# A graph network's second layer norm: the factor applied to z instead of to h

**Trace summary.** One profiled execution on the slowest core, in us unless ns is written; L12 is line 12 of the kernel. 1 busy time (PEld: TensorE's weight loads), 2 busy tenths in 40 slices (PEclk: granted clock), 3 DMA queues, 4 the chain that ended last, 5 costly groups with the idle time before them and its releaser, 6 DMA issues.

```text
span 4249.9 us, 58472 instructions
## 1 busy us (share of the span) xinstructions
PE 2236.7 (53%) x12290; PEld 1811.9 (43%) x12291; DVE 3025.6 (71%) x9203; ACT 2174.1 (51%) x9095; POOL 3008.9 (71%) x3151
## 2 busy tenths in 40 slices
PE   4566666766787787879785333232232332332332
PEld 1344544555666576768665222222222222222221
DVE  8775556666677777888666877777777777777776
ACT  2768777786877786732652433333333333333332
POOL 5777777777777777777107777777777777777773
PEclk6565655565555655655897555555555555555555
DMA  8553333333444444545311222222222222222222
GB/s 232 160 148 100 89 84 78 92 86 86 93 100 93 97 105 97 112 100 115 79 34 29 38 36 36 36 36 36 36 36 36 36 36 36 35 36 36 35 36 80
DMA packets 726919, 308.40 MB, mean 73 GB/s; under 512 B 661869, under 2 KB 662029, under 8 KB 726480
## 3 DMA queue, kind: packets, MB, share of 16 engines
q1 hardware_dynamic: 612608, 160.26, 19.1%
q0 software_dynamic: 100032, 105.80, 12.0%
q10 hardware_dynamic: 13968, 39.17, 2.6%
HBM read 206.21 MB, written 98.73 MB: 72 GB/s over the span
## 4 chain that ended last, share of the span: by engine, by line
POOL 48%; issue 19%; PE 11%; ACT 7%; DVE 7%; DMA 6%; DVEq 1%; SPq 1%; POOLq 0%; ACTq 0%
POOL zg L661 32%; POOL sorted_dram L633 16%; PE half_banks L1014 4%; DMA z_sb<-sorted_dram 3%; ACT z_sb L725 2%; ACT ohp L741 2%; ACT ohj L743 2%; DMA sorted_dram<-ea_sb,idx 2%; DVE work L1400 2%; PE half_banks L1032 1%; PE half_banks L1181 1%; DVE oh_all L1310 1%; DVEq L1389 1%; ACT half_banks L860 1%; PE half_banks L1116 1%
## 5 line engine op out<-in xcount | busy, mean ns | idle before, releaser
L633 POOL DMA_INDIRECT sorted_dram<-ea_sb,idx x1563 | 1516.2, 970 | 501.8 <-issue 460.8
L661 POOL DMA_INDIRECT zg<-z_dram,idx x1563 | 1485.1, 950 | 524.3 <-issue 524.3
L1014 PE MATMUL half_banks<-z_sb,zg 128*128 128x65 f32 x4280 | 919.3, 393 | 415.7 <-DVE work L1400 380.5
L1014 PEld LDWEIGHTS half_banks<-z_sb,zg 128*128 128x128 f32 x4280 | 882.1, 305 | 573.9 <-DVE zg L1413 532.3
L860 ACT ACTIVATE half_banks<-half_banks,f_s 128x80 f32<-128x80 f32 x1568 | 358.5, 316 | 896.6 <-DVE half_banks L1786 896.6
L1195 PE MATMUL low_banks<-ident,f_max 80*128 80x80 f32 x196 | 77.5, 395 | 1126.1 <-DVE f_max L1842 1126.1
L741 ACT ACTIVATE ohp<-trow,zg 128x128 bf16<-128x128 f32 x1568 | 477.2, 386 | 270.2 <-PE low_banks L991 262.5
L725 ACT ACTIVATE z_sb<-z_sb 128x98 f32<-128x98 f32 x1560 | 417.5, 269 | 316.8 <-DVE z_sb L1328 316.7
L1201 PE MATMUL low_banks<-zg,work 128*80 128x68 f32 x3136 | 470.8, 345 | 198.3 <-ACT work L875 198.3
L1195 PEld LDWEIGHTS low_banks<-ident,f_max 80*128 80x128 f32 x196 | 35.6, 182 | 1192.7 <-DVE f_max L1842 1192.7
L1400 DVE TENSOR_TENSOR work<-work,half_banks 128x65 f32 x2140 | 462.4, 216 | 106.2 <-DVE work L1400 58.0
(11 more groups left out here) (315 smaller groups left out, 3553.8 us busy)
## 6 DMA issues: line engine op xcount, KB each, us to landing
z_sb<-sorted_dram SPq DMA_DIRECT2D x592, 132.0 KB
ea_sb<-in_edge_attr_dram SPq DMA_DIRECT2D x195, 256.0 KB
sorted_dram<-ea_sb,idx POOLq DMA_INDIRECT x1563
zg<-z_dram,idx POOLq DMA_INDIRECT x1563
sorted_dram<-big_b ACTq DMA_DIRECT2D x4, 3333.0 KB, 14.4
sorted_dram<-big_b ACTq DMA_DIRECT2D x4, 3069.0 KB, 12.7
f_t<-t_dram SPq DMA_DIRECT2D x196, 40.0 KB, 2.9
sorted_dram<-big_b ACTq DMA_DIRECT2D x4, 1353.0 KB, 11.1
```

Source lines behind the costliest of these rows:

```text
L633: g_.indirect_dma_start(out=sorted_dram[BUF[c]][:, :], out_offset=bass.IndirectOffsetOnAxis(ap=idx[0:n, m % 4, g:g + 1], axis=0), in_=ea_s ...
L661: g_.indirect_dma_start(out=zg[0:n, s, g, 0:ZW + 1], out_offset=None, in_=z_dram[:, :], in_offset=bass.IndirectOffsetOnAxis(ap=idx[0:n, s, ...
L1014: ins = t_.matmul(banks[4 + n % 3][:, u * AW:(u + 1) * AW], oh_step[:, n % 3, u, :], es_sb[:, n % 4, u, 0:AW], start=True, stop=True)
```

**Old kernel.**

| | us |
|---|---|
| time before, median of 3 runs (4249.18 to 4251.44) | 4250.11 |
| the profiled execution's own time | 4251.76 |
| its span in the trace | 4249.9 |
| last addition to x begins, from the span's start | 2178.41 |
| the norm's reciprocal begins | 2182.80 |
| first z taken from PSUM begins | 2192.26 |
| first gather of z issued | 2220.87 |

**Task.**

```python
h = jnp.maximum(_layernorm(x, axis=-1), 0.0)
x = x + _L0_gnn_ref(h, edge_index, edge_attr_64, ...)     # sums over edges, two dense layers
h = jnp.maximum(_layernorm(x, axis=-1), 0.0)              # the second norm: (x - mean) / sqrt(var + eps)
x = x + _L1_gnn_ref(h, edge_attr_2, src, dst, ...)        # z = h @ W_fc.T, moments of z over the edges,
                                                          # attention scores, softmax by destination, sums
```

**Modification.** The factor no longer multiplies h before the transposes: `max(d, 0)` alone is transposed and multiplied with W_fc, and z is multiplied by the factor where it leaves PSUM (a factor of a row is above zero and passes through the maximum and the product). `h2` for pieces 0 and 1 is moved ahead of the last chunk's `new_x`. ScalarE copies the first piece's transposes before it takes the root. TensorE waits, ahead of the first z product, for the last addition to x, which reads one of the banks.

```diff
             squares(NC - 1)
-            act.wait_ge(s_vv, 2)
-            a_.activation(var_sb[:, :], var_sb[:, :], ACT.Sqrt).then_inc(s_std, 1)
-
             for c in range(NB // CZ):
+                if c == 1:
+                    act.wait_ge(s_vv, 2)
+                    a_.activation(var_sb[:, :], var_sb[:, :], ACT.Sqrt).then_inc(s_std, 1)
                 act.wait_ge(s_tr2, c + 1)
...
             def zs(c):
                 pe.wait_ge(s_trs2, c + 2)
+                if c == 0:
+                    pe.wait_ge(s_x1, NC + 1)
...
+            def h2(c):
+                at = slice(c * CZ, (c + 1) * CZ)
+                if c >= 2:
+                    dve.wait_ge(s_tr2, c - 1)
+                dve.wait_ge(s_d2, 2 * c + 2)
+                v_.tensor_scalar(h2s[c % 2].rearrange("p (b f) -> p b f", b=CZ), d_sb[:, at, :], 0.0, None, ALU.max
+                                 ).then_inc(s_h2, 1)
+
             for c in range(NC - 3, NC):
                 if c + 2 < NC:
                     table_sums(c + 2, (c + 2) // 2, c % 2)
+                if c == NC - 1:
+                    dve.wait_ge(s_hid, 2 * NC)
+                    h2(0)
+                    dve.wait_ge(s_tr, NC - 1)
+                    h2(1)
                 new_x(c)
                 variance(c - 1)
             variance(NC - 1)
...
-            dve.wait_ge(s_d2, NC)
-
-
-            def h2(c):
-                at = slice(c * CZ, (c + 1) * CZ)
-                if c >= 2:
-                    dve.wait_ge(s_tr2, c - 1)
-                v_.scalar_tensor_tensor(out=h2s[c % 2].rearrange("p (b f) -> p b f", b=CZ), in0=d_sb[:, at, :],
-                                        scalar=0.0, in1=rstd_sb[:, at].unsqueeze(2).to_broadcast([P, CZ, D]),
-                                        op0=ALU.max, op1=ALU.mult).then_inc(s_h2, 1)
...
-                    v_.tensor_copy(z_sb[:, at:at + n, 0:ZW], zs[:, :, 0:ZW])
-                    ins = v_.tensor_copy(t_sb[:, at:at + n], zs[:, :, D + 1])
+                    scale = rstd_sb[:, at:at + n]
+                    v_.tensor_tensor(z_sb[:, at:at + n, 0:ZW], zs[:, :, 0:ZW],
+                                     scale.unsqueeze(2).to_broadcast([P, n, ZW]), ALU.mult)
+                    ins = v_.tensor_tensor(t_sb[:, at:at + n], zs[:, :, D + 1], scale, ALU.mult)
                 ins.then_inc(s_z, 1)
...
             dve.wait_ge(s_agg, 1)
-            h2(0)
-            h2(1)
             for c in range(NB // CZ):
                 if c + 2 < NB // CZ:
                     h2(c + 2)
                 z_out(c)
```

**Estimate beforehand.** The prediction took one chain of TensorE, ScalarE and VectorE steps to set the order where the change acts. 4.7 us won at the first z, less some 0.3 for the clock, gave 4.4 off 4250.1: 4245.7 us, range 4243.2 to 4248.4.

**Outcome.** Change in run time: -0.16%.

The changed kernel takes 4242.94 us (median of 21 runs, 4240.75 to 4245.72), the one before 4249.83 us beside it (21 runs, 4247.72 to 4252.08). The ratio is 0.9984, 95% interval 0.9977 to 0.9991: 6.9 us, or 0.16%, and clear of noise. The forecast's range had ended at 4243.2.

A forecast was written before the change was run, and what follows sets the result against it.

The forecast's parts named there:

- The time of the first z: In the z stretch: first z ready near 2187.5 us, where VectorE took it out at 2192.26; 4.7 us won.
- TensorE starting again at half clock behind its pause: Behind the first transposes: TensorE pauses and was expected to start again at the 0.51 clock, second transposes taking 1.73 us.
- Some 0.3 us that this would still cost the second product: At the second z product: slow clock running on into it costs some 0.3 us of the gain.
- The pace of the later pieces: From 2192 us: later pieces keep their pace, TensorE busy 26.09 of 27 us, multiply out of PSUM costing the copy's 0.56 us.
- the forecast's way to a slower kernel: Multiply over twice the copy's time, seven pieces losing about 0.8 us each; last addition 2 us later: 4253.5 us; slower 0.03.
- The early maxima: On VectorE ahead of the last addition to x: the two maxima fit into its wait for the last layer 2.
- The step that failed: At the moments: the gain moves their 392 matmuls, which stand on the chain of waits, and through them the gathers.
- The gain reaching the end whole: From the moments through the gathers to the kernel's end: the gain arrives whole, 4.4 us of 4250.1.

**Why the time fell short of the range by a hair, and which step was wrong.**

The main cause of the measured gain is the one forecast: two pieces' maxima, one piece's transposes, copies and product no longer wait for the norm's reciprocal. With the factor left at z but this early work put back behind the reciprocal, the kernel took 4248.79 us against 4249.31 before; with it, on the same chip, 4243.55. So 5.2 of 5.8 us are order. The half microsecond that is left fits the cheaper maximum (0.62 us a piece in place of 1.09), but is within the noise.

- The time of the first z. The prediction had it ready near 2187.5 us, 4.7 us earlier. It was taken out at 2187.60, 4.66 us earlier than 2192.26, and 4.86 us less behind the last addition. This step held, but that it held to 0.2 us is partly luck. A second trace of the changed kernel had its first z 1.1 us sooner still, because TensorE's clock fell only behind the second transposes, and two traces of the kernel before with extra matmuls ahead of the moments, and so behind this stretch, had their first z 13.28 and 13.29 us behind the last addition in place of 13.85. So pairs of traces differ here by 4.3 to 6.0 us.
- TensorE starting again at half clock behind its pause: so it was in the first trace, where the second transposes took 1.73 us at a granted clock of 0.50. In the second trace they still ran at full clock behind the same pause of 3.41 us (0.95 us), and the clock fell behind them. The Trainium skill's page "TensorE: Matmul & The Clock Gate" (What's actually happening) states that an array that has been idle runs at 1.2 GHz and, kept busy, at 2.4; the two levels in the trace, 0.50 and 1.00, agree.
- Some 0.3 us that this would still cost the second product. That did not come: the clock was back by 2188.3 and the product started at 2189.19, its twelve matmuls taking 1.59 us as in the kernel before.
- The pace of the later pieces: unchanged. From the first z taken out to the start of the moments, both kernels take 37.92 us. The multiply out of PSUM costs VectorE 0.56 us for 390 elements, exactly what the copy cost, so the forecast's way to a slower kernel (a multiply at twice the copy's time) had nothing behind it. The Trainium skill's page "VectorE: DVE Perf Modes" (Why PSUM operands drop a tier) states that any operand in PSUM caps an fp32 operation at the plain (1×) rate; the equal 0.56 us agree.
- The early maxima: they fitted into VectorE's wait for layer 2, as the prediction said. They ended at 2178.61 us, where the addition began.
- The step that failed: the moments' 392 matmuls were taken to move as they were. They also became shorter, 45.80 us in place of 46.90. After the same 10.27 us pause the clock was back 3.6 us behind the restart, where in the kernel before it took 5.9. The other traces bear this out: the first 98 of these matmuls took 14.05 and 14.03 us in the kernel before and in the one with the early work put back, and 12.95 and 13.05 in two traces of the changed kernel. With extra matmuls put into the pause they took 11.1 to 11.2 in both orders. So a term of 1.1 us, with opposite sign to the 0.3 us subtracted for the clock, was missing from the sum. The prediction, 4245.7 us in a range from 4243.2 to 4248.4, looked at the clock in the z stretch, and not at the next stretch that starts from a pause; the measured 4242.94 lies 0.3 us below that range.
- The gain reaching the end whole. It did: from the scores' constant (the sum over the moments that the attention scores need) to the last gather all traces took 1904 to 1905 us.

With these terms the traces of the kernel before and of the changed one differ by 4.86 and 1.28 us up to the scores' constant (1.1 of the 1.28 are the moments), less 0.2 by which the stretch ahead of the change differed, and their spans by 6.0 (4249.9 to 4243.9). The medians differ by 6.9 in one comparison and 5.8 in the other, and stretches that the change does not touch differ by 1 to 2 us between single traces: the last addition started anywhere from 2176.8 to 2178.7 us. So some 0.9 us of the 6.9 have no named place. Of the 2.8 us between the forecast and the measured time, 1.1 are then the moments, 0.2 lie right behind them, 0.3 are the cost that did not come, 0.3 the time before itself (4250.11 from three runs, 4249.83 from 21), and 0.9 stay open.

Whether the earlier return of the clock in the moments belongs to the new order for good, or fell so in the traces at hand, is open: two traces of each order agree, which is little. With 43 extra matmuls in the pause, which take the clock's part in the moments away, the two kernels were 4.9 us apart; with 72, which outlast the pause, 6.0. The two together do not settle it.

**What to carry to other kernels.**

A row factor that is positive passes through a maximum and a product, so it can be applied where the result leaves PSUM; here that cost nothing, as a copy of the same 0.56 us was there anyway. Its worth is then the work that no longer waits for it: here 8.7 us between reciprocal and first z became 3.8. And when a stretch moves, look at every later stretch that begins from a pause of TensorE: the same matmuls may meet another clock, here 1.1 us on a gain of 6 to 7.

**What the runs showed of the hardware.**

The time from TensorE's restart to the full clock varied more than expected: 7.1 us in the z stretch of the kernel before (restart 2184.74, full at 2191.8), about 5.5 in that of the kernel after, and 5.9 and 3.6 at the moments. The pause itself was the same 10.27 us in the last two, so its length alone does not tell the cost: the slow start lost 2.9 us in one and 1.8 in the other, against 11.11 us for the same 98 matmuls at full clock.

An fp32 matmul of 128 columns is two instructions here: 72 in the program were 144 in the trace, 16.34 us in all, 0.113 us each at full clock. (So the moments' 392 are 196 in the program.)

The end of the kernel, from the last gather to the end of the span, took 61.5 to 62.7 us in six traces, and 58.9 and 59.1 in the two with 43 extra matmuls inside the pause ahead of the moments. In it each step stores a window of the table and loads the next. The chain of waits of the kernel before shows a quick store and load, then a slow pair:

```profile
4203.10 1.48 DMA tab_dram<-tab
4204.72 1.69 DMA tab<-tab_dram
...
4207.79 3.48 DMA tab_dram<-tab
4211.41 2.96 DMA tab<-tab_dram
```

The same two steps in the kernel before with the 43 matmuls:

```profile
4198.91 1.48 DMA tab_dram<-tab
4200.53 1.65 DMA tab<-tab_dram
...
4203.56 1.47 DMA tab_dram<-tab
4205.18 1.78 DMA tab<-tab_dram
```

The second pair makes 3.2 us of the 3.8 by which the ends of these two traces differ. What sets it apart shows in the DMA queues: in all six traces with the long end one packet of an instruction queue (0.02 MB) moved during the slow store (3.2 to 3.6 us) and another during the slow load (2.9 to 3.3). In the two traces with the 43 matmuls one such packet came behind the second store's data, none moved during the load, and the pair took 1.47 to 1.48 and 1.78 to 2.01 us. That the loading of instructions holds the transfers up is not shown, as no run changed that alone; the traces show the coincidence. The shorter end is the likely place of the 2.9 us by which the kernel before gained more with the 43 matmuls (5.8 us) than its moments explain (2.9).
